# Scatters released by the transposed scores, with the third parts of queries and keys made between them

### What does this kernel compute?

```python
def reference(x, Wqkv, Wproj, bproj, gate_w, gate_b, w1, b1, w2, b2):   # x: (32, 256, 128)
    xn = _layernorm(x, axis=-1)
    # attention
    q, k, v = split(xn @ Wqkv.T)                      # each (32, 16, 256, 8)
    q = q * cos + _rotate_half(q) * sin
    k = k * cos + _rotate_half(k) * sin
    scores = jnp.einsum('bhqd,bhkd->bhqk', q, k) * scale
    allow = (j <= i) & (jnp.abs(i - j) <= 64)
    attn = softmax(where(allow, scores, -inf))
    y = jnp.einsum('bhqk,bhkd->bhqd', attn, v)
    att = y.transpose(0, 2, 1, 3).reshape(B, T, C) @ Wproj.T + bproj
    # experts
    xf = xn.reshape(-1, 128)
    weights, indices = top_k(xf @ gate_w.T + gate_b, 2)
    weights = softmax(weights, axis=-1)
    moe = 0
    for e in range(8):
        w_e = sum(weights * (indices == e), axis=-1, keepdims=True)
        h = gelu(xf @ w1[e] + b1[e], approximate=False)
        moe = moe + w_e * (h @ w2[e] + b2[e])
    return x + att + moe.reshape(x.shape)
```

### What does the change do?

- A scatter of step `q` waits for the transposed scores of unit `q` (`e_st`), where it waited for the plain scores of unit `q + 10` (`e_sc`).
- The third part `lo` of the later sequences (from number 12 on) moves from the step behind the last unit of a sequence, after that unit's scatters, to between the first and the second scatter of that unit. Its write to HBM keeps its place in the list.
- The nine parts of the page table, one per step from step 30 to 38, become one every fourth step from 33 to 65.
- The split of the maxima (`msplit`) moves from the end of one step to the next step, behind `norm_y`.
- The bias rows of the packed experts, one DMA of all eight at step 49, become eight DMAs, each ahead of its expert's first weights, from step 1 to 43.

```diff
--- before.py
+++ after.py
@@ -55,8 +55,8 @@
 
     first = ((), (), (), (("yT", -7),))
     middle = ((("add", 20), ("out", -4), ("mput", 4), ("residual", -8)), (("hi", 19),),
-              (("norm_y", -6), ("rest", 18), ("mget", 2), ("expand", 2)), (("rope", 21), ("mid", 17)))
-    late = ((("turn_qk", 20), ("lo", 16), ("write", 16)), (("turn_o", -5), ("msplit", 7), ("write", 15)),
+              (("norm_y", -6), ("msplit", 6), ("rest", 18), ("mget", 2), ("expand", 2)), (("rope", 21), ("mid", 17)))
+    late = ((("turn_qk", 20), ("write", 16)), (("turn_o", -5), ("write", 15)),
             (("qk", 22), ("turn_y", -6)), (("lo", 17), ("vload", 5), ("load", 13), ("proj", -7), ("turn_m", 5)))
 
     def norm_first(q):
@@ -70,8 +70,9 @@
     def norm_middle(q):
         if q - ROUTE in (7, 8):
             order.append(("route", q - ROUTE - 1))
-        if ROUTE + 12 <= q < ROUTE + 21:
-            order.append(("table", q - ROUTE - 12))
+        k, r = divmod(q - ROUTE - 15, 4)
+        if r == 0 and 0 <= k < 9:
+            order.append(("table", k))
 
     def norm_late(q):
         i, k = divmod(q - FIRST, 4)
@@ -96,7 +97,7 @@
             order.append(("ones", q + 9))
         if q - FIRST in (4, 5, 6):
             order.append(("bias", q - FIRST - 4))
-        if q >= 1 and q % 3 == 1 and q // 3 <= 2 * NE:
+        if q >= 1 and q % 3 == 1 and q // 3 < 2 * NE:
             order.append(("pack", q // 3 // 2, q // 3 % 2))
 
         if q - ROUTE in (0, 1, 3, 4, 5, 6, 8, 9):
@@ -109,7 +110,7 @@
     def put(stages, q):
         for what, d in stages[q % 4]:
 
-            if what in ("lo", "write") and (d == (17 if what == "lo" else 16)) != ((q + d) // 4 < SOON):
+            if what in ("lo", "write") and (what == "lo" or d == 16) != ((q + d) // 4 < SOON):
                 continue
             if 0 <= (q + d) // 4 < (FREE if what in ("turn_m", "mput", "mget") else NP):
                 order.append((what, (q + d) // 4))
@@ -165,10 +166,17 @@
             order.extend([("etr", 0), ("etr", 1)])
 
 
+
+        third = ("lo", (q + 17) // 4) if q % 4 == 3 and SOON <= (q + 17) // 4 < NP else None
         due += SPREAD[q % 4] if q >= routed else 0
         while moved < 2 * NT and moved < due:
-            order.append(("scatter", moved // 2, moved % 2, q + AHEAD + 1))
+            order.append(("scatter", moved // 2, moved % 2, q + 1))
             moved += 1
+            if third is not None:
+                order.append(third)
+                third = None
+        if third is not None:
+            order.append(third)
 
 
         k = q - (4 * CUT + 2)
@@ -371,7 +379,7 @@
         LOADS_Q = 4 * 16
         LOADS_C = 16
         LOADS_K = 3 * 16
-        PACKED = 16 * (2 * NE + 2)
+        PACKED = 16 * (3 * NE + 1)
         TABLE = 33
         PNRM = 14
         ON_POOL, ON_ACT = (0, 3, 4), (1, 2, 5)
@@ -456,10 +464,10 @@
                     e.dma_start(b2d, b2s[:, 0, :]).then_inc(d_b2, 16)
                 elif what == "pack":
                     ex = a[0]
-                    if ex == NE:
-                        e.wait_ge(d_b2, 16)
-                        e.dma_start(Wd[:, :, 1028:WE], b2d.unsqueeze(1).broadcast_to((NE, P, P))).then_inc(d_bt, 16)
-                    elif a[1] == 0:
+                    if a[1] == 0:
+                        if ex == 0:
+                            e.wait_ge(d_b2, 16)
+                        e.dma_start(Wd[ex, :, 1028:WE], b2d[ex:ex + 1, :].broadcast_to((P, P))).then_inc(d_bt, 16)
                         e.dma_start(Wd[ex, :, 0:512], w1[ex]).then_inc(d_bt, 16)
                     else:
                         e.dma_start(Wd[ex, :, 512:1024].rearrange("p (c d) -> p c d", c=4),
@@ -1288,7 +1296,7 @@
                         e.wait_ge(v_xn, GR[2])
                         e.wait_ge(a_xn, (NT - GR[2]) // 2)
                         e.wait_ge(p_xn, (NT - GR[2]) // 2)
-                    e.wait_ge(e_sc, min(unit_, NU))
+                    e.wait_ge(e_st, unit_)
                     e.indirect_dma_start(out=Xs, out_offset=bass.IndirectOffsetOnAxis(ap=pos[:, n, u:u + 1], axis=0),
                                          in_=xn[:, u, :], in_offset=None).then_inc(d_sc[n], 16)
                 elif what == "down":
```

### What did one profiled run look like?

One profiled execution on the slowest core, in us unless ns is written; L12 is line 12 of the kernel. 1 busy time (PEld: TensorE's weight loads), 2 busy tenths in 40 slices (PEclk: granted clock), 3 DMA queues, 4 the chain that ended last, 5 costly groups with the idle time before them and its releaser, 6 DMA issues.

```text
span 765.9 us, 26391 instructions
## 1 busy us (share of the span) xinstructions
PE 677.1 (88%) x10175; PEld 532.0 (69%) x10175; DVE 475.1 (62%) x1366; ACT 357.2 (47%) x681; POOL 372.3 (49%) x461
## 2 busy tenths in 40 slices
PE   6677999888888898888889989999999999998785
PEld 3555776556565666555656889999998998995563
DVE  6786877997775666666757634444444444444754
ACT  1345776544444544444545633444344444444452
POOL 1763341445655655666553244554454544443433
PEclk7798999998899999999989999999999999998987
DMA  9588787758776666656648778787777776775968
GB/s 260 174 206 228 189 223 191 191 155 232 189 199 174 186 170 169 178 152 176 183 139 217 196 231 248 222 237 233 241 228 240 227 241 223 224 218 131 279 197 254
DMA packets 156236, 157.92 MB, mean 206 GB/s; under 512 B 20224, under 2 KB 131096, under 8 KB 156112
## 3 DMA queue, kind: packets, MB, share of 16 engines
q1 hardware_dynamic: 141576, 135.29, 63.0%
q0 software_dynamic: 8416, 17.51, 6.7%
q10 hardware_dynamic: 6120, 3.43, 1.7%
HBM read 102.19 MB, written 58.61 MB: 210 GB/s over the span
## 4 chain that ended last, share of the span: by engine, by line
PE 71%; DVE 11%; issue 7%; DMA 7%; SPq 1%; another core or an unknown queue 1%; ACT 0%; ACTq 0%; POOL 0%; POOLq 0%; DVEq 0%
PE ps L762 14%; PE ps L749 14%; PE ps L697 9%; PE ps L632 5%; PE ps L639 5%; PE ps L605 4%; DVE mx L1004 3%; PE ps L681 3%; DMA xn<-slots_x 2%; PE ps L616 2%; PE ps L725 2%; PE ps L674 2%; PE ps L670 2%; PE ps L735 2%; PE ps L710 2%
## 5 line engine op out<-in xcount | busy, mean ns | idle before, releaser
L1004 DVE TENSOR_REDUCE mx<-ps 128x8 f32<-128x1024 f32 x128 | 156.5, 1223 | 111.1 <-PE ps L639 105.9
L1183 ACT ACTIVATE PT<-ps 128x1024 f32<-128x1024 f32 x128 | 131.0, 1023 | 152.7 <-PE ps L681 110.1
L1298 POOL DMA_INDIRECT chosen_y<-xn,to x135 | 129.2, 957 | 140.7 <-DVE xn L1072 115.8
L1205 ACT ACTIVATE hb<-ps,xn 128x256 f32<-128x256 f32 x284 | 112.2, 461 | 147.9 <-PE ps L749 136.9
L1292 POOL DMA_INDIRECT slots_x<-xn,pos x128 | 126.7, 990 | 100.8 <-PE ps L639 68.7
L762 PEld LDWEIGHTS ps<-xn,hb 128*128 128x128 f32 x1080 | 131.0, 192 | 4.2 <-ACT hb L1205 1.0
L762 PE MATMUL ps<-xn,hb 128*128 128x128 f32 x1080 | 132.2, 275 | 0.4 <-ACT hb L1205 0.3
L749 PE MATMUL ps<-xn 128*128 128x256 f32 (+1 forms) x568 | 129.9, 372 | 0.0
L697 PE MATMUL ps<-PT,V 128*32 128x64 f32 (+1 forms) x3072 | 100.3, 253 | 15.5 <-issue 13.8
L749 PEld LDWEIGHTS ps<-xn 128*128 128x128 f32 x568 | 100.2, 192 | 10.5 <-issue 0.2
L697 PEld LDWEIGHTS ps<-PT,V 128*32 128x32 f32 x3072 | 65.2, 116 | 31.8 <-issue 21.9
(11 more groups left out here) (151 smaller groups left out, 892.0 us busy)
## 6 DMA issues: line engine op xcount, KB each, us to landing
xn<-experts SPq DMA_DIRECT2D x71, 578.0 KB
QK<-stack SPq DMA_DIRECT2D x128, 192.0 KB
stack<-sp SPq DMA_DIRECT2D x64, 192.0 KB
xn<-slots_x SPq DMA_DIRECT2D x64, 132.0 KB
stack<-sp SPq DMA_DIRECT2D x64, 128.0 KB
xn<-chosen_y SPq DMA_DIRECT2D x32, 256.0 KB, 5.1
stack<-sp SPq DMA_DIRECT2D x64, 64.0 KB
Vc<-values SPq DMA_DIRECT2D x32, 128.0 KB
```

Source lines behind the costliest of these rows:

```text
L1004: e.tensor_reduce(mo[:, :, :, c, t], ps[:, 0:2, :].rearrange("p g (h k) -> p g h k", k=P), AX.X, ALU.max, negate=True).then_inc(v_mx, 1)
L1183: e.activation(PT[:, u % 2, :], ps[:, stb(u):stb(u) + 2, :].rearrange("p c k -> p (c k)"), ACT.Exp, scale=SCALE).then_inc(a_exp, 1)
L1205: e.activation(hb[:, s, c, 0:m], ps[:, 2 * s + c // 2, (c % 2) * SL:(c % 2) * SL + m], ACT.Gelu, bias=b1b[:, i % NW, c:c + 1]).then_inc(a_ ...
L1298: e.indirect_dma_start(out=Ys, out_offset=bass.IndirectOffsetOnAxis(ap=to[:, i % 4, j:j + 1], axis=0), in_=yb[:, i % 4, j, :], in_offset=N ...
```

### What were the times without the change?

| what | value |
|---|---|
| median of 3 runs | 763.75 us (761.75 to 764.96) |
| profiled execution, its own time | 767.68 us |
| its span | 765.9 us |
| mean granted TensorE clock | 0.943 |
| TensorE busy, matmuls | 677.1 us (88%) |
| VectorE busy | 475.1 us (62%) |
| ScalarE busy | 357.2 us (47%) |
| GpSimd busy | 372.3 us (49%) |
| DMA moved | 157.92 MB, mean 206 GB/s |
| chain that ended last | PE 71%, DVE 11%, issue 7%, DMA 7% |

### What was expected?

The prediction took TensorE to set the pace where the change acts. From 763.75 us it took 5 us (4.5 for broken scatter runs, at most 0.5 for the table), giving 759 us, likely between 750 and 769.

### Faster or slower?

Change in run time: +3.7%.

The changed kernel takes 792.2 us (785.92 to 796.55, median of 10 runs) against 764.13 us (758.75 to 770.04, 10 runs). The ratio is 1.037, 95% interval 1.033 to 1.041: slower by some 28 us. Ratios leave out runs of a slower state of the chip, so they can differ a little from the quotient of two medians.

What follows compares the result with a forecast made beforehand.

Steps and rivals of the forecast that it cites:

- The earlier release: Scatters are released by the transposed scores, about a microsecond or two earlier in a unit; no cost was given for it.
- TensorE sets the pace: In a clean block of four attention units TensorE is busy 11.63 of 13.20 us, VectorE 9.12, GpSimd 8.07.
- Runs of scatters slow TensorE, and the third parts break them up: Third parts between a block's last unit's first and second scatters return at most some 9 us; half, 4.5 us, expected.
- The table and the bias copies: Table work leaves a stretch with VectorE busy 13.16 of 15.00 us, at most 0.5 us gained; split bias copies, nothing.
- The way it could end slower: Third parts' stores, ready some 3 us sooner, fall on loads of next queries and keys: about 770 us; slower: 0.24.

### Why was the prediction wrong?

**The main cause.** The change let the scatters (GpSimd's indirect DMAs) start as soon as the transposed scores, which feed ScalarE's exponentials, are done, where they had waited for the plain scores, from which VectorE takes the maxima. Scatters under way hold up what TensorE tells the other engines, and the change moved them from behind the plain scores to in front of their end. The scatters now run while the plain scores finish, and VectorE learns of those up to 3.57 us late: 27 of the 71 maxima taken in that stage start over 0.5 us late in the changed kernel, by 42.5 us in all, and none in the kernel before. The next plain scores wait for that maximum, so the delay stands in the loop that sets the pace. With nothing but this wait put back, the kernel took 764.11 us, 0.998 of the kernel before (0.9945 to 1.0022); with nothing but this wait changed, 782.71 us, 1.022 (1.018 to 1.026). The rest, up to 1.037, comes only when the third parts of queries and keys stand between the early scatters as well.

**The earlier release, taken as free: this step failed.** The prediction said that scatters would start a microsecond or two sooner in a unit and gave that no price. It looked at how long scatters take on GpSimd, which has room, and not at what they do to a message that is sent while they run. The trace of before already showed it: 14 exponentials waited 33.4 us for a releaser without a name, because in that kernel the scatters of a unit ran when the next transposed scores ended. There it cost little. The next transposed scores need the exponential, but behind a late one they still started 0.48 us after its end (median of 41), and TensorE is never seen waiting for an exponential in that stage. After the change 2 exponentials of 71 are late instead of 41, and 27 maxima instead of none.

**TensorE sets the pace, by busy time: true of the kernel before, but no measure of the reserve.** VectorE's 9.12 us busy in a block of 13.20 (four units) seemed far from a limit. But in the loop of scores, maximum, next scores, the next scores started 0.57 us after the maximum's end on the median of before, and late maxima are late by 1.6 us on the mean (42.5 / 27). TensorE's waits for a maximum rose from 2.3 to 21.5 us. A share of busy time doesn't show such a reserve.

**Runs of scatters slow TensorE, and the third parts break them up: the first half right, the gain not found.** TensorE does come in small groups while scatters run one behind another. Breaking the run returned nothing that could be measured: with the old wait and all the moved steps the ratio is 0.998, where 5 us, a ratio of 0.993, had been summed. That sum lies just below the interval of 0.9945 to 1.0022. With the early wait the third parts even cost. The wait and the third parts together took 791.88 us (1.032), the change without the third parts 777.9 us (1.016). Behind them, a scatter held back falls on the plain scores of the next unit: these take over 1 us in 18 of 71 units with the third parts between, in 3 with the early wait alone. How much of the difference that makes, and how much the lower clock, is not shown.

**The table and the bias copies: small, as said.** The change with the third parts put back, which keeps table, biases and the split of the maxima, is at 1.016 (1.008 to 1.025), the early wait by itself at 1.022 (1.018 to 1.026). The first is no slower, so no cost of the table, the biases or the split is seen.

**The way it could end slower was another one.** The prediction named the stores of the third parts falling on loads, for 770 us. With the third parts moved and only the wait as before, the kernel took 764.11 us: the loss follows the wait and not the stores. Nor are the DMA engines fuller. They moved less per time after than before (from 200 to 400 us, 154 and 162 GB/s against 180 and 166), and in one stall of the changed kernel, from 295.8 to 298.9 us, they moved only 75 GB/s on the mean.

**The clock.** In the scatters' stage the mean granted clock fell from 0.94 to 0.89 (1.00 is the level of 2.4 GHz, 0.50 that of 1.2 GHz). From 200 to 400 us it was 0.88 in place of 0.90 and 0.97, with TensorE busy 82.9% of the time in place of 87.2%. Of the 22.4 us that the stage grew, 15.5 are idle time of TensorE and 6.9 are longer busy time. Against the kernel with the wait alone put back, which had a clock of 0.96, they are 9.7 and 14.7 of 24.4. In blocks at a clock of 1.00, TensorE's busy time had not grown (11.44 and 11.64 us against 11.63 and 12.19), so the longer busy time goes with the clock. The late messages cost without it too: those two blocks grew by 1.1 and 0.4 us, and with the third parts put back the stage had the clock of before, 0.94, and yet took 272.1 us in place of 264.2, with 14.3 us more idling. Why the clock was lower was not tested.

A page of the Trainium skill helps in reading the scatters' bars. Its "Perfetto Trace Analysis", section "DMA Instruction — SWDGE (GPSIMD)", says that the profile's end of such a DMA is the end of descriptor generation, not of the data movement. The trace agrees: a scatter's bar runs from 295.77 to 296.73, and its recorded completion counts come between 297.87 and 298.85. So this scatter is under way for 2.1 to 3.1 us where its bar shows 0.96.

### What carries over to other kernels?

Before a wait is moved so that indirect DMAs start sooner, look at which engine's news from TensorE falls into the time behind each issue (2 to 3 us here), and whether that news is in the loop that sets the pace. Release them by the message that matters most, so that it has arrived before they start, and let the delay fall on one with slack. A wait whose releaser the profile can't name is worth a look even where it costs nothing: it tells which message the next change may put in its place.

### What did the runs show of the hardware?

With scatters issued back to back from GpSimd, VectorE and ScalarE got the semaphore updates of matmuls late, VectorE up to 3.57 us behind the end that the profile gives, and matmuls came in groups, of three to five in one stretch, 0.5 to 0.8 us from start to start. The lateness follows the scatters: with the whole change, the maximum of a block's second unit was late in 11 of 12 cases where the unit has two scatters and in 2 of 6 where it has one, and that of the third unit in 10 of 10 with three scatters and in 2 of 7 with two.

Instruction loading does not explain it. Both kernels load the same on the instruction queue with the most traffic (82 packets, 1.34 MB), and of the 27 late maxima only 9 saw such a load start between the end of their scores and their own start.

Which part of a scatter holds the messages up, its descriptors, its writes to HBM or its own completion counts, was not tried and stays open, as does whether the matmuls complete late or only their signals come late.
